# A recommender tower: spreading two groups of ids by TensorE in place of broadcast loads

## The edit

The ids of all six groups are also loaded as 24 rows of 1 KB, ahead of the index load. VectorE casts them to float. For the first two groups TensorE multiplies each row with a selecting column (one column of an identity, repeated 128 times), which puts the row on all 128 partitions in PSUM; ScalarE copies the first half of a group's 1024 ids to `wide`, VectorE the second, both back to int32. The two broadcast loads are gone. The identity adds 24 columns to the `early` load. Everything that makes comparisons for these two groups waits for both copies.

```diff
 T_BANKS = 6
+SPREAD = 2
...
-        early_sb = sb("early_sb", [128, GG + 4 * V_MAX])
+        early_sb = sb("early_sb", [128, GG + 4 * V_MAX + PG * SLOTS])
+        ids_raw = sb("ids_raw", [PG * SLOTS, PER_CORE], I32)
+        ids_row = sb("ids_row", [PG * SLOTS, PER_CORE])
...
+        def only_slot(g, r):
+            at = GG + 4 * V_MAX + SLOTS * g + r
+            return early_sb[0:PG * SLOTS, at:at + 1].to_broadcast([PG * SLOTS, 128])
...
+        def spread_ps(n):
+            return t_ps[:, n, :, :].rearrange("p k n -> p (k n)")
...
+        def wait_wide(engine, g):
+            if g < SPREAD:
+                engine.wait_ge(spread_act, g + 1)
+                engine.wait_ge(spread_dve, g + 1)
+            else:
+                engine.wait_ge(wide_in[g], 16)
...
 # in hots() of GpSimd, ScalarE and VectorE
-                pool.wait_ge(wide_in[g], 16)
+                wait_wide(pool, g)
...
 # SyncE
+            sp.dma_start(ids_raw[:, :], pick_ids.rearrange("g (r n) -> (g r) n", r=SLOTS)).then_inc(ids_in, 16)
             sp.dma_start(index[:, :, :], ids).then_inc(index_in, 16)
-            load_wide(sp, 0)
-            load_wide(sp, 1)
             load_table(sp, 1)
...
 # ScalarE, ahead of its comparisons
+            for g in range(SPREAD):
+                act.wait_ge(spread_mm, 2 * g + 1)
+                nc.scalar.activation(wide[:, g, 0:2 * PER_CORE], spread_ps(2 * g), ACT.Copy).then_inc(spread_act, 1)
...
 # VectorE, ahead of the index additions
+            dve.wait_ge(ids_in, 16)
+            nc.vector.tensor_copy(ids_row[:, :], ids_raw[:, :]).then_inc(ids_ok, 1)
             dve.wait_ge(early_in, 16)
             dve.wait_ge(index_in, 16)
...
 # VectorE, behind the index additions and ahead of its comparisons
+            for g in range(SPREAD):
+                dve.wait_ge(spread_mm, 2 * g + 2)
+                nc.vector.tensor_copy(wide[:, g, 2 * PER_CORE:], spread_ps(2 * g + 1)).then_inc(spread_dve, 1)
...
 # TensorE, behind the warm-up matmuls
+            pe.wait_ge(ids_ok, 1)
+            pe.wait_ge(early_in, 16)
+            for g in range(SPREAD):
+                for r in range(SLOTS):
+                    part = nc.tensor.matmul(t_ps[:, 2 * g + r // 2, r % 2, :], only_slot(g, r), ids_row[:, :], start=True, stop=True)
+                    if r % 2:
+                        part.then_inc(spread_mm, 1)
```

More of the change, by code:

```diff
@@ L184, in hid2_ps @@
             return t_ps[:, M1 + m, 0, :]
-        index_in, early_in = sem("index_in"), sem("early_in")
+        def spread_ps(n):
+            return t_ps[:, n, :, :].rearrange("p k n -> p (k n)")
+        index_in, early_in, ids_in = sem("index_in"), sem("early_in"), sem("ids_in")
+        ids_ok, spread_mm, spread_act, spread_dve = sem("ids_ok"), sem("spread_mm"), sem("spread_act"), sem("spread_dve")
         gathered = [sem(f"gathered{k}") for k in range(AHEAD)]
@@ L291, in hots @@
                 n = block_no(g, v)
-                act.wait_ge(wide_in[g], 16)
+                wait_wide(act, g)
                 if n >= HOT_RING:
@@ L350, in hots @@
                 n = block_no(g, v)
-                dve.wait_ge(wide_in[g], 16)
+                wait_wide(dve, g)
                 if n >= HOT_RING:
@@ L631 @@
         "pick_tables": pick_tables,
-        "early": np.concatenate([base, rows[0], -rows[0], rows[1], -rows[1]], axis=1),
+        "early": np.concatenate([base, rows[0], -rows[0], rows[1], -rows[1],
+                                 np.eye(128, PG * SLOTS, dtype=np.float32)], axis=1),
         "table": all_rows,
```

## The program it belongs to

```python
e = jnp.stack([tbl_0[ids[:, 0]], ..., tbl_39[ids[:, 39]]], axis=1)     # 2048 x 40 x 32
xi, xj = e[:, idx_i, :], e[:, idx_j, :]                                # 780 pairs
t = jnp.einsum('bpe,pef->bpf', xi, W)
p = jnp.einsum('bpf,bpf->bp', t, xj)
h = p @ dense_w + dense_b                                              # 16 wide
z = layernorm(h, eps=1e-3) * gamma + beta
h = relu(concat([z, dense_ctx]) @ W_top1 + b_top1)
y = relu(h @ W_top2 + b_top2) @ W_top3
```

## The kernel as it stood

| | before |
|---|---|
| median of 3 runs | 137.56 us (137.25 to 138.22) |
| the profiled execution's own time | 136.93 us |
| its span on the slowest core | 135.1 us |
| busy: TensorE / VectorE / GpSimd / ScalarE | 107.8 / 82.8 / 69.5 / 46.7 us |
| chain that ended last: TensorE / GpSimd / DMA / issue | 39% / 26% / 18% / 11% |
| DMA traffic over the span | 13.83 MB |
| broadcast ids (6 loads of 512 KB), issue to landing | 9.3 us, median |

### Profiler output for the unedited kernel

One profiled execution on the slowest core, in us unless ns is written; L12 is line 12 of the kernel. 1 busy time (PEld: TensorE's weight loads), 2 busy tenths in 40 slices (PEclk: granted clock), 3 DMA queues, 4 the chain that ended last, 5 costly groups with the idle time before them and its releaser, 6 DMA issues.

```text
span 135.1 us, 3374 instructions; the slowest of 8 cores (130.5 to 135.1 us)
## 1 busy us (share of the span) xinstructions
PE 107.8 (80%) x1488; PEld 57.4 (42%) x1488; DVE 82.8 (61%) x86; ACT 46.7 (35%) x53; POOL 69.5 (51%) x48
## 2 busy tenths in 40 slices
PE   6403998955907999985479999999984999999692
PEld 5200452422502536532125565644543445547580
DVE  1019999798520577708606848997938669970401
ACT  3019149948407999169950011000000000002210
POOL 0519797999198968989989962343220000000000
PEclk9955589999996899999968999999997579999999
DMA  5899999999999980000000000000000000000000
GB/s 31 149 330 270 249 247 381 357 369 215 200 209 283 389 264 27 10 10 7 10 5 10 12 10 5 5 10 5 10 10 0 0 0 5 0 0 5 0 0 0
DMA packets 5846, 13.83 MB, mean 102 GB/s; under 512 B 1480, under 2 KB 2632, under 8 KB 5576
## 3 DMA queue, kind: packets, MB, share of 16 engines
q1 hardware_dynamic: 4368, 12.55, 33.5%
q0 software_dynamic: 1024, 0.53, 2.4%
q10 hardware_dynamic: 440, 0.55, 1.6%
HBM read 13.62 MB, written 0.00 MB: 101 GB/s over the span
## 4 chain that ended last, share of the span: by engine, by line
PE 39%; POOL 26%; DMA 18%; issue 11%; DVE 2%; ACT 0%; SPq 0%; POOLq 0%; DVEq 0%
POOL hot L228 17%; PE t_ps L442 12%; DMA x_rows<-in_table,index 12%; PE h_ps L491 11%; POOL x_rows L243 9%; PE picked_ps L431 8%; DMA wide<-in_pick_ids 6%; PE t_ps L565 3%; PE t_ps L446 2%; PE t_ps L528 1%; DVE u L373 1%; DVE hid L415 1%; PE t_ps L543 0%; DVE ln_rstd L411 0%; DVE hid L417 0%
## 5 line engine op out<-in xcount | busy, mean ns | idle before, releaser
L373 DVE TENSOR_TENSOR u<-t_ps,x_cols 128x1024 f32<-128x1024 f32 x50 | 58.3, 1217 | 27.6 <-PE t_ps L442 21.4
L243 POOL DMA_INDIRECT x_rows<-in_table,index x32 | 32.6, 1019 | 26.1 <-DMA x_rows<-in_table,index 14.7
L431 PE MATMUL picked_ps<-hot,tables_sb 128*32 128x256 f32 x368 | 26.3, 424 | 19.1 <-POOL hot L228 10.9
L228 POOL TENSOR_SCALAR hot<-wide,early_sb 128x1024 f32<-128x1024 int32 x12 | 36.7, 3060 | 3.5 <-DMA wide<-in_pick_ids 2.9
L442 PE MATMUL t_ps<-x_cols,w_sb 32*128 32x256 f32 x360 | 35.5, 438 | 3.2 <-DVE u L373 2.4
L442 PEld LDWEIGHTS t_ps<-x_cols,w_sb 32*128 32x128 f32 x360 | 21.8, 202 | 17.3 <-issue 10.1
L491 PE MATMUL h_ps<-u,dw 128*16 128x256 f32 x400 | 28.5, 401 | 0.0
L431 PEld LDWEIGHTS picked_ps<-hot,tables_sb 128*32 128x32 f32 x368 | 11.7, 119 | 32.3 <-POOL hot L228 14.1
L354 DVE TENSOR_SCALAR hot<-wide,early_sb 128x1024 f32<-128x1024 int32 x23 | 20.4, 962 | 5.9 <-DMA wide<-in_pick_ids 5.9
L297 ACT ACTIVATE hot<-wide,early_sb 128x1024 f32<-128x1024 int32 x19 | 21.6, 1138 | 6.9 <-DMA wide<-in_pick_ids 6.1
L300 ACT ACTIVATE hot<-hot 128x1024 f32<-128x1024 f32 x19 | 20.1, 1059 | 0.6
(11 more groups left out here) (36 smaller groups left out, 21.3 us busy)
## 6 DMA issues: line engine op xcount, KB each, us to landing
wide<-in_pick_ids SPq DMA_DIRECT2D x6, 512.0 KB, 9.3
tables_sb<-in_pick_tables SPq DMA_DIRECT2D x6, 320.0 KB
dw<-in_dense_w SPq DMA_DIRECT2D x4, 304.0 KB
w_sb<-in_w_pairs SPq DMA_DIRECT2D x1, 1216.0 KB
tables_sb<-in_pick_tables SPq DMA_DIRECT2D x4, 256.0 KB, 10.3
w_sb<-in_w_pairs SPq DMA_DIRECT2D x1, 960.0 KB
w_sb<-in_w_pairs SPq DMA_DIRECT2D x1, 704.0 KB
consts_sb<-in_consts SPq DMA_DIRECT2D x1, 562.0 KB
```

The source lines that it names most:

```text
L228: nc.gpsimd.tensor_scalar(hot[:, n % HOT_RING, :], wide[:, g % WIDE_RING, :], row_of(g, v, 0), None, ALU.is_equal).then_inc(hot_pool, 1)
L243: pool.indirect_dma_start(x_rows[:, j, n, :], None, table, bass.IndirectOffsetOnAxis(ap=index[:, j, n:n + 1], axis=0),).then_inc(gathered[ ...
L373: nc.vector.tensor_tensor(u[:, n % U_RING], t_ps[:, bank:bank + 2], x.to_broadcast([128, 2, 2, PER_CORE]), ALU.mult).then_inc(u_ok, 1)
L431: last = nc.tensor.matmul(pick_ps(g)[r * EMB:(r + 1) * EMB, :], tables_sb[:, PICK_AT[g] + v, r * EMB:(r + 1) * EMB], hot[:, ring, r * PER_ ...
```

## Timing with the edit

The edit cost 1.4% of the run time.

| | before | after |
|---|---|---|
| median of 20 runs each, side by side | 136.71 us | 138.50 us |
| ratio after / before, 95% interval | | 1.0143 (1.0100 to 1.0186) |
| the profiled execution's own time | 136.93 us | 139.23 us |
| its span on the slowest core | 135.1 us | 137.4 us |
| busy: TensorE / VectorE / GpSimd / ScalarE | 107.8 / 82.8 / 69.5 / 46.7 us | 113.4 / 84.8 / 67.8 / 47.8 us |

The kernel became 1.4% slower. Ratios and mean spans here are taken over executions in which no die was disturbed, while medians are over all of them, so the two need not agree in the last digits.

What follows compares the result with a forecast made beforehand. The prediction took GpSimd's 2.90 us wait for the broadcast ids as the bound where the change acts. GpSimd's 2.2 us gain less 0.2 for contention gave 137.56 minus 2.0, 135.5 us, 8 in 10 between 133.9 and 137.4.

Steps and rivals of the forecast that it cites:

- a shift of GpSimd's start reaches the end: From 9.72 us to its last gathers GpSimd is nearly never idle, so its first comparison's 2.2 us gain should reach the end.
- Gathers about 0.45 us later: At the head, the ids' load queued ahead of the indices delays the gathers about 0.45 us; GpSimd is free near 7.3.
- VectorE 0.3 us earlier: At its first comparisons, VectorE, copying for both groups first (group 1 ready near 9.4 us), gains 0.3 us.
- GpSimd's ids at 7.5 us: Four spread matmuls end near 6.9 us, a copy takes 0.7, so group 0 is ready near 7.5; GpSimd gains 2.2.
- The freed megabyte: Removing two 512 KB loads brings tables and weights in sooner; GpSimd's later stop of 2.74 us may shrink a little.
- The rival that was named, a slow spread: Spread at 0.76 us per matmul ends near 11.1, VectorE starts 2.1 us late, about 139.5 us; slower by over 1%: 0.09.

## Review

### Why the prediction was wrong

It forecast 135.5 us, a gain of 2.0; the kernel became 1.4% slower, 138.5 against 136.7 us side by side. The main cause: the change delays the two starts that it should have advanced. The index load, pushed to second place in its queue, puts the first gather at 5.99 us instead of 4.02 (mean of the eight cores), and VectorE, which must copy for both groups behind a spread that itself stands behind the warm-up, begins its comparisons at 11.15 us instead of 8.33. With the index load first again and VectorE's second copy moved behind its first five comparisons, the ratio to the kernel before falls from 1.0143 (1.0100 to 1.0186) to 0.9937 (0.9869 to 1.0004): the loss is gone. The index load's part is shown: with the copy moved and the index load left second, the ratio stays at 1.0083 (1.0035 to 1.0131), and the mean core's span 1.5 us above that of before. The copy's part is argued: with only the index load moved, the ratio was 1.0118 (0.9991 to 1.0246) and, from two runs, 1.0120 (1.0042 to 1.0197), while the mean core's span was already back at that of before.

- **That a shift of GpSimd's start reaches the end: it fits the runs, but is not singled out.** With the two broadcast loads gone and the ids set to zero, GpSimd's second comparison came 1.7 us earlier and the last gather 2.5 us earlier (means), and the time went from 137.16 to 133.86 us, ratio 0.988 (0.973 to 1.003). VectorE began 5 us earlier there as well. And GpSimd's head is not all: in the kernel before with only the ids' load added, and in the changed kernel with only VectorE's second copy moved, the second comparison started at the same 16.1 us (mean), but the last gather at 97.25 and at 99.51.
- **Gathers about 0.45 us later: this step failed.** It priced the second place at 0.45 us, about what it takes to issue one load (0.42 us). The landing counted: the 16 KB of indices took 5.0 us from issue instead of 2.5 on the profiled core, among the table loads, and the gathers went out 2.0 us later on the mean core, 2.8 on the profiled one. That ate GpSimd's 2.90 us of idle time, so its first comparison began at 9.75 instead of the forecast 7.5. With gathers later, the fourth also waited for the first to land, 3.40 us, which the sum did not have.
- **VectorE 0.3 us earlier: this step failed.** The copies were to end at 9.4 us; VectorE could begin at 10.33 on the profiled core, where the spread began at 5.56 us instead of 4.99 and took 4.13 us instead of 3.7. The later end of the warm-up is not the reason: on the core where the warm-up ended at 5.02 VectorE began at 10.34 too. The spread was priced at one rate, but TensorE fell to the lower of its clock levels in the course of it on six cores (granted clock 0.50, beginning between 7.5 and 9.1 us), and on two, by the pace of its records, had not risen from it. The spread ended near 9.7 us on the six, whenever it began, and near 12.9 on the two. Besides, 9.65, VectorE's start before, was the latest of the eight cores, whose broadcasts let it start from 6.95 on, and the warm-up's end at 4.99 was the earliest of the eight; the latest was 5.82. One core gave both bounds in the change's favour. On the mean core VectorE lost 2.8 us.
- **GpSimd's ids at 7.5 us: mis-sized.** On the profiled core VectorE's copy for group 0 ended at 8.28 us. With the index load first, GpSimd's first comparison started at 8.86 us on the mean core, where the broadcast gave 8.39. The spread is no faster than the load that it replaces, so even without the two delays little is left to win: 0.6% with both edits, and the interval of that reaches 1.0004.
- **The freed megabyte: no gain seen.** GpSimd's later stop, which was to shrink from 2.74 us, took 3.55 us on the profiled core.
- **The rival that was named, a slow spread: half right.** It foresaw VectorE at 11.8 us and a time of 139.5 us. On six cores of the changed kernel the spread ran at 0.49 to 0.59 us per matmul, near the forecast 0.46, and on two at 0.90, with VectorE at 13.58. The rival had the late VectorE, not the late indices.

What stays open: how much VectorE's second copy costs, and by which path it reaches the end. Its removal from the front shortened GpSimd's wait at the second comparison to 0.36 us, from 1.20 and 0.92 in two executions with only the index load moved, but the first multiplication did not come earlier (25.4 us against 25.4 and 25.1). Open too is why late gathers reach the end only in company, and whether TensorE's spread costs by itself: the run that kept it with nobody waiting was slowed by VectorE's comparisons holding up GpSimd's gather issue.

### What to carry to other kernels

A small load costs its place: before one is put ahead of another, ask what the second one starts, and take the second's landing among the large loads (5.0 us here against 2.5), not its issue time, as the price. The slowest core's trace is an extreme, and a replacement timed against that core's late transfer is timed against the easiest opponent; read the same line on every core. When two engines wait at the head of a kernel, freeing one alone may show nothing: here two edits gave 2.0% together (1.0143 to 0.9937) and 0.2 to 0.6% each, which is within the intervals.

### What the runs showed of the hardware

In the run that kept the spread with nobody waiting, VectorE ran seven comparisons of 0.67 us on end (128x1024, int32 in, float out). A gather issue on GpSimd took 5.1 to 5.8 us meanwhile, on each of the eight cores, instead of 0.95 to 1.1, and ended 0.1 to 1.0 us behind the last of them. The Trainium skill's page "SBUF — State Buffer", section "SBUF: two separate sides", tells of a port pair that VectorE and GpSimd share as an exclusive lock: while VectorE runs an operation in a two-port mode, GpSimd can't write a gather's descriptors. That the issue was held agrees with it; whether these comparisons run in that mode, no row here shows. Not one comparison but all seven held the issue, and on one core the issue had begun 0.25 us ahead of the first of them (4.04 against 4.29 us) and was held 5.08 us all the same. With the two broadcast loads left out of the kernel before, and the same comparisons begun before the gather's issue, the issue took 1.50 us:

```profile
3.50 9.56 DVE L353 TENSOR_SCALAR hot<-wide,early_sb 128x1024 f32<-128x1024 int32 x10
4.38 1.50 POOL L244 DMA_INDIRECT x_rows<-in_table,index  x1 [2.70 <-DVE index L397]
```

The ten comparisons take 0.96 us each on the mean, but eight of them took 0.73 to 0.89 us; the two long ones, 2.03 and 1.82 us, stood beside GpSimd's second gather issue and its first comparison. Which of the two engines pays is thus not settled by the order of their starts alone, and no run here settles it.

The eight spread matmuls took 3.9 to 5.2 us on most cores and 7.19 us on one or two of eight, in every profiled execution that had the spread, and not always on the same core. By the pace of the records, the long case is TensorE at the lower of its clock levels throughout, although the granted clock reads 1.00 there.
